# Column order of the attention logits: permuted when they are made instead of when they are transposed in blocks

### What does this kernel compute?

```
# layer 1                                        # layer 3, 4 heads
q, k, v = split_heads(h @ W.T + b)               e = f1[:, :, :, None] + f2[:, :, None, :]
s = einsum('bhqd,bhkd->bhqk', q, k) * scale      e = where(e > 0, e, 0.01 * e)
s = where(adj == 0, -inf, s)                     e = where(adj > 0, e, NEG_INF)
p = softmax(s)                                   p = softmax(e)
out = einsum('bhqk,bhkd->bhqd', p, v)            out = einsum('bhnm,bhmo->bhno', p, Wh)
x = layernorm(x + (concat(out) @ Wo.T + bo))     ...elu, single head, ffn, x = layernorm(x + ...)
```

### What was edited?

The columns of the logits of layers 1 and 3 are made in the order (c, j, s). In layer 1 VectorE writes the keys in that order when it takes them from their bank; in layer 3 the row of `fbc` is made by a matmul with a column-permuted identity, into a permuted view of the bank. The block transposition then reads 512 floats in one run and writes runs of 128. `maximum` and, in part b, `maxima` read the bf16 mask with a step of four elements. The constant `ident_cs` is made once on GpSimd. The table TURNS has other orders for all engines.

```diff
 TURNS = {
-    "sp": "9f 2b 4f 2b 4f 4b 1e",
+    "sp": "9f 2b 5f 2b 3f 4b 1e",
...
+        ident_cs = sb("ident_cs", [P, P])
...
                 for t in range(T):
                     drained(nodes_job(part, b, h, t))
-                    last = turn(job, t * P, whs[:, t, n + 1:n + 2].broadcast_to([P, P]))
+                    column = whs[:, t, n + 1:n + 2].broadcast_to([P, P])
+                    if part == "b":
+                        last = pe.matmul(job.bank[:, :].rearrange("p (c j s) -> p j c s", c=G4, j=T)[:, t], column,
+                                         ident_cs[:, :], start=True, stop=True)
+                    else:
+                        last = turn(job, t * P, column)
...
+            pool.tensor_copy(ident_cs[:, :].rearrange("p (c s) -> p c s", c=G4),
+                             ident[:, :].rearrange("p (s c) -> p c s", c=G4)).then_inc(s_id, 1)
...
+            def in_order(row):
+                return row.rearrange("p (m c) -> p c m", c=G4)
+
+            def by_c(row):
+                return row.rearrange("p (c m) -> p c m", c=G4)
...
-                    dve.tensor_tensor_reduce(z[:, t, :], z[:, t, :], mask[:, t, :], -1.0, 3e38, ALU.add, ALU.min,
+                    zt, masked = z[:, t, :], mask[:, t, :]
+                    if part == "b":
+                        zt, masked = by_c(zt), in_order(masked)
+                    dve.tensor_tensor_reduce(zt, zt, masked, -1.0, 3e38, ALU.add, ALU.min,
...
-                dve.tensor_tensor_reduce(Z["f"][:, g, :], job.bank[:, :], mask[:, t, :], -SCALE, 3e38,
+                dve.tensor_tensor_reduce(by_c(Z["f"][:, g, :]), by_c(job.bank[:, :]), in_order(mask[:, t, :]), -SCALE, 3e38,
...
-                dve.transpose(S[part][:, half, :, tile].rearrange("p c j r -> p j c r"),
-                              Z[part][:, t].rearrange("p (j s c) -> p j c s", j=T, c=G4)
-                              ).then_inc(turned(part, n, t)[0], 1)
+                dve.transpose(S[part][:, half, :, tile].rearrange("p c j r -> p c (j r)"),
+                              by_c(Z[part][:, t])).then_inc(turned(part, n, t)[0], 1)
...
-                            dve.tensor_scalar(qkt[:, 1, m, :], job.bank[:, :], BQK[:, 1, m:m + 1], None,
-                                              ALU.add).then_inc(job.drained, 1)
+                            dve.tensor_scalar(by_c(qkt[:, 1, m, :]), in_order(job.bank[:, :]), BQK[:, 1, m:m + 1], None, ALU.add).then_inc(job.drained, 1)
```

More of the change, by code:

```diff
@@ L399, in _ @@
             pe.wait_ge(s_early, 16 * N_EARLY)
-            pe.wait_ge(s_id, 3)
+            pe.wait_ge(s_id, 4)
             hts = ht[:, :, :].rearrange("p k n -> p (k n)")
@@ L824, in _ @@
             pool.memset(minus_half[:, :], -0.5).then_inc(s_id, 1)
-            pool.wait_ge(s_id, 3)
+            pool.wait_ge(s_id, 2)
+            pool.tensor_copy(ident_cs[:, :].rearrange("p (c s) -> p c s", c=G4),
+                             ident[:, :].rearrange("p (s c) -> p c s", c=G4)).then_inc(s_id, 1)
+            pool.wait_ge(s_id, 4)
             def row(v):
```

### Where does the old version spend its time?

One profiled execution on the slowest core, in us unless ns is written; L12 is line 12 of the kernel. 1 busy time (PEld: TensorE's weight loads), 2 busy tenths in 40 slices (PEclk: granted clock), 3 DMA queues, 4 the chain that ended last, 5 costly groups with the idle time before them and its releaser, 6 DMA issues. The chain is left out here.

```text
span 2751.8 us, 34051 instructions
## 1 busy us (share of the span) xinstructions
PE 2320.5 (84%) x10636; PEld 1495.3 (54%) x10636; DVE 2024.7 (74%) x4497; ACT 1534.3 (56%) x3461; POOL 242.7 (9%) x183
## 2 busy tenths in 40 slices
PE   6478989888898988889898888989898897978766
PEld 4244646556464655656465564646466464644634
DVE  4658597786959788696978869697886959688352
ACT  3336474664747466464746647464664747465432
POOL 0000000010110101011010101001010100101000
PEclk7688999999999999999999999989999999989888
DMA  5415052432515244251524324152432415143010
GB/s 163 96 46 131 23 138 55 100 93 62 123 31 135 57 100 93 62 123 31 138 54 100 92 68 117 41 129 58 100 88 69 116 38 139 46 100 85 23 46 16
DMA packets 231762, 228.65 MB, mean 83 GB/s; under 512 B 26272, under 2 KB 226208, under 8 KB 231200
## 3 DMA queue, kind: packets, MB, share of 16 engines
q1 hardware_dynamic: 231584, 226.48, 34.3%
HBM read 16.66 MB, written 8.39 MB: 9 GB/s over the span
## 5 line engine op out<-in xcount | busy, mean ns | idle before, releaser
L912 DVE STREAM_TRANSPOSE Sf<-Zf 128x512 f32<-128x512 f32 x512 | 534.3, 1092 | 40.8 <-DMA ptf<-Sf 40.0
L552 PE MATMUL b_ring<-ptb,whb 128*128 128x512 f32 x1024 | 473.9, 612 | 36.9 <-issue 32.7
L728 ACT ACTIVATE Zf<-Zf,GQ 128x512 f32<-128x512 f32 x512 | 364.4, 714 | 185.5 <-DVE GQ L902 185.4
L902 DVE CUSTOM_DVE_ANT_0 Zf<-s_ring,mask 128x512 f32<-128x512 f32 x512 | 325.0, 691 | 33.5 <-PE s_ring L568 33.3
L488 PE MATMUL b_ring<-W,xtb 128*128 128x258 f32 x1024 | 296.5, 431 | 54.2 <-DVE pre L970 36.4
L552 PEld LDWEIGHTS b_ring<-ptb,whb 128*128 128x128 f32 x1024 | 194.3, 196 | 258.9 <-issue 250.9
L894 DVE CUSTOM_DVE_ANT_0 Zb<-Zb,mask 128x512 f32<-128x512 f32 x320 | 208.5, 680 | 140.1 <-ACT Zb L709 140.1
L488 PEld LDWEIGHTS b_ring<-W,xtb 128*128 128x128 f32 x1024 | 202.5, 211 | 178.0 <-DVE pre L970 59.8
L694 ACT ACTIVATE whb<-b_ring 128x258 f32<-128x258 f32 x320 | 118.4, 379 | 297.9 <-PE b_ring L498 213.5
L912 DVE STREAM_TRANSPOSE Sb<-Zb 128x512 f32<-128x512 f32 x256 | 266.4, 1106 | 6.1 <-ACT Zb L717 6.1
L568 PE MATMUL s_ring<-qkt 32*128 32x512 f32 x1024 | 157.9, 687 | 107.4 <-DVE GQ L902 105.6
(11 more groups left out here) (121 smaller groups left out, 3614.3 us busy)
## 6 DMA issues: line engine op xcount, KB each, us to landing
ptf<-Sf SPq DMA_DIRECT2D x1024, 128.0 KB, 2.7
ptb<-Sb SPq DMA_DIRECT2D x512, 128.0 KB, 2.7
x_in<-x_dram SPq DMA_DIRECT2D x16, 512.0 KB, 3.6
out_dram<-ob SPq DMA_DIRECT2D x16, 512.0 KB, 2.6
W<-w_dram SPq DMA_DIRECT2D x2, 1024.0 KB, 11.9
Zb<-adj_dram SPq DMA_DIRECT2D x1, 1024.0 KB, 6.5
ht<-w3t_dram SPq DMA_DIRECT2D x1, 1024.0 KB, 7.2
ht<-w4t_dram SPq DMA_DIRECT2D x1, 1024.0 KB, 9.4
```

Of the source, the lines that this page charges most:

```text
L552: last = pe.matmul(job.bank[:, :], whb[:, h % 2, j, k * P:(k + 1) * P], ptb[:, :, :, j, :].rearrange("p a t r -> p t a r"), start=j == 0, ...
L728: act.activation(z, z, ACT.Exp, bias=GQ[:, q % 2, g:g + 1], scale=-1.0, accum_out=zs1[:, t, HG * m + g:HG * m + g + 1]).then_inc(probs["f" ...
L902: dve.tensor_tensor_reduce(Z["f"][:, g, :], job.bank[:, :], mask[:, t, :], -SCALE, 3e38, ALU.add, ALU.min, GQ[:, q % 2, g:g + 1]).then_inc ...
L912: dve.transpose(S[part][:, half, :, tile].rearrange("p c j r -> p j c r"), Z[part][:, t].rearrange("p (j s c) -> p j c s", j=T, c=G4)).the ...
```

### How fast was the old version?

| | before |
|---|---|
| median of 3 runs | 2755.68 us |
| the profiled execution | 2753.54 us, span 2751.8 us |
| TensorE (PE) busy | 2320.5 us, 84% |
| VectorE (DVE) busy | 2024.7 us, 74% |
| ScalarE (ACT) busy | 1534.3 us, 56% |
| mean granted TensorE clock | 0.938 of full speed |
| DMA engines busy (queue q1) | 34.3% |

### What happened to the run time?

Change in run time: -5.0%.

The kernel after the change takes 2618.89 us (median of 4 runs, 2615.55 to 2621.84) against 2756.81 us before: a ratio of 0.950, 95% interval 0.9483 to 0.9516, so 138 us less. The forecast was 2595 us in 2500 to 2700.

The account below looks back on a forecast made before the run. VectorE was taken to set the pace where the change acts, then TensorE's own 140 us to bound the 160 us period. A gain of 10 us per graph, 16 times, made 160 us: 2595 us, range 2500 to 2700.

Parts of the forecast that it names:

- VectorE sets the pace: In the 60 us from 1150 to 1210, VectorE is busy for 57.4 us, TensorE for 46.9 and ScalarE for 44.2.
- the wait that was named for it: TensorE's largest wait, 105.6 us, for VectorE to empty banks of logits; cited as evidence that VectorE sets the pace.
- The stepped mask: Minima of layers 1 and 3: the mask's step is only 8 bytes against 16, so their times stay as they are.
- The strongest way to the other side: Transposition stays slow, stepped mask slows 768 minima by 0.4 us: 310 us more VectorE work, about 2910 us; slower: 0.09.
- How much of VectorE's saving would reach the end: Of 310 us less VectorE work, 10 us of 160 per graph, 16 times: 160 us off the kernel's time.
- the step on what would cap it: After the saving, TensorE's own 140 us bound the period, and DMAs, already at 0.64 to 0.68, must come faster.
- the crowded stretch: Saturated rounds, 1150 to 1210 us: most of the 19 us given back per period, where TensorE idles 13 of 60.
- the little more that was forecast from the clock: TensorE's clock, at 0.87 in one of these stretches, may give a little more; no size was given.

### Why was the prediction right, and where it missed?

**The main cause is the read step of VectorE's block transposition.** With a float every 16 bytes a transposition of 128x512 took 1.09 to 1.11 us; with 512 floats in one run it takes 0.68 to 0.69. The prediction said 0.40 us less for each of 768, 310 us in all; the trace shows 299. With the new column order alone, and the order of the engines' steps as it was, the kernel took 2632.5 us, against 2761.6 before: 129 us of the gain. With the step order alone it took 2786.7 us, slower than before. With only the write made in long runs, and the read still stepped, the transposition stayed at 1.09 us and the kernel at 2759.8 us, a ratio of 0.9992. So the gain needs the read in one run; neither the new step order nor long runs in the write makes it by itself. A read in one run with short runs in the write was not tried. The Trainium skill, "SBUF — State Buffer", section "Specifications (TRN2)", says that the memory has lines of 16 bytes and that a stream needs at least two hits in a line for full bandwidth. The trace agrees on both sides: one float per 16 bytes cost 0.4 us more, and the bf16 mask, one value per 8 bytes and so two in a line, cost nothing.

**That VectorE sets the pace held, but the wait that was named for it is only a small part of what the change took away.** The prediction pointed at TensorE's largest wait, 105.6 us for VectorE to empty the banks of logits. With the new column order alone this wait was still 97.8 us; with the new step order alone it fell to 35.0, in a kernel that was slower. What the short transposition took away were other waits of TensorE for VectorE: with the columns alone TensorE's waits for VectorE fell by 90 us, from 262 to 172 in all, among them that for the reciprocals of layer 3 (RZb) from 36.7 to 14.3, that for the buffer ob from 28.0 to 9.6, and that of a later projection for the same banks of logits from 22.5 to 1.4.

**The stepped mask was free, as forecast.** The masked minimum of layer 1 took 691 ns before and 681 after. The strongest way to the other side, minima slower by 0.4 us and a transposition that stays slow, fell on both of its halves.

**How much of VectorE's saving would reach the end was about right, 160 us forecast and 138 measured, but the step on what would cap it was incomplete, and that the numbers lie so close is in part luck.** The prediction said that TensorE's own 140 us would bound the period of 160 us, and took 10 us per graph, a choice and not a sum; 138 us over 16 graphs is 8.6. It mentioned that the DMAs would have to come faster, but gave this no price. That is the term that was missing. The DMAs move the transposed blocks to the partitions where TensorE uses them. With half of these moves left out, so that half of the blocks keep old data, the kernel took 2539.7 us, 79 us less than after the change and less than the forecast, so TensorE's own work was not yet the bound. VectorE's wait for the DMAs that empty the target of its transposition fell from 83.6 to 11.5 us by it, and TensorE's idle time ahead of the matmuls that use the moved blocks of layer 3 from 70.8 to 12.2. Before the change these were 40.0 and 36.9. VectorE's wait grew with the short transposition (117.1 us with the new columns alone, 35.8 with the new step order alone), so there part of what VectorE gained turned into waiting. TensorE's grew mostly with the step order (63.8 with the order alone, 44.7 with the columns alone). How much of the 79 us was there before the change is open.

**VectorE's busy time fell by 229 us and not by the 299 of the transpositions.** Two other groups account for 55 of the difference: the minimum over logits of layers 0 and 2 went from 85.1 to 113.1 us, and the last scaling and addition of the layer norm from 29.0 to 56.4. They go with the new step order: with the order new and the columns old they took 112.6 and 56.4 us, with the columns new and the order old 85.4 and 28.5. With the columns new and the order old VectorE's busy time fell by 283 us, and the kernel still took 14 us longer than with both changes, so these 55 us do not explain why 138 us came and not 160. How they come about stands in the last section.

**That the saving would come mostly in the crowded stretch, where VectorE was busy for 57 of 60 us, was not tested.** Two thirds of the transpositions, 32 of 48 in a period, lay in that stretch of the kernel before, of layer 1 and of layer 3. What was tested is the layers. With layer 3 put back to its old order, and layer 1 in the new, the kernel took 2667.6 us: two thirds of the transpositions gave 69% of the gain. Those of layer 3 counted nearly as much each.

**Small terms.** Taking the keys out of their bank with a step of four floats was put at 0.4 us for each of 32, 13 us; it cost nothing, 749 ns before and 750 after. The matmuls for the broadcast row of layer 3 were to cost what the transpositions had cost, and that was wrong: one instruction takes the same, 284 ns against 286, but each of 256 transpositions became two matmul instructions, and the row's work on TensorE (with the 64 transpositions of the fifth head) grew from 54.5 to 84.1 us, 30 us that the prediction put at nothing. TensorE's mean granted clock rose from 0.938 to 0.956, and its busy time fell by 31 us in spite of this added work. That fits the little more that was forecast from the clock; no run separates it.

### What carries over to other kernels?

Ask of every VectorE instruction that takes longer than others of its size how many bytes lie between neighbours of its innermost read; if it is one float per 16 bytes of SBUF, as in the block transposition here, try to permute the data where it is made, at an instruction that does not pay for it. Count the instructions there: the keys took their step at 750 ns as before, but the permuted broadcast row needed two matmul instructions in place of one transposition. Put the step on the narrow operand: the bf16 mask with a step of four took its step for nothing. And when an engine becomes faster, look at once for what frees its output buffer, for that wait may be the next to grow: here from 40.0 to 83.6 us. The largest wait of a profile need not be the one that a change shortens.

### What did the runs show of the hardware that was not expected?

**A step that costs 0.4 us in one place costs nothing in another.** The transposition read from SBUF with 16 bytes between floats took 1.09 us against 0.69 (1086 ns also when its write was in long runs), but taking 128x512 floats out of a PSUM bank with the same 16 bytes took 750 ns, as without a step. These are two different instructions, so it is open whether the memory or the instruction makes the difference.

**VectorE stood still behind GpSimd.** The two groups that became longer (the minimum over logits of layers 0 and 2, 85.1 to 113.1 us, and the last step of the layer norm, 29.0 to 56.4) did so almost wholly in a single instruction per graph. The order of time of VectorE, and then of GpSimd, in the kernel after (start, duration, instruction):

```profile
1156.26 2.80 DVE L915 CUSTOM_DVE_ANT_0 Zf<-Zf,mask 128x512 f32<-128x512 f32 x1
...
1158.99 0.68 DVE L990 TENSOR_TENSOR pre<-b_ring,rzbb 128x512 f32<-128x512 f32 x1
...
1200.36 3.66 DVE L1022 SCALAR_TENSOR_TENSOR ob<-ob,RSe,xb 128x256 f32<-128x256 f32 x4
```

```profile
1156.16 2.35 POOL L867 TENSOR_TENSOR ob<-ob,B 128x1024 f32<-128x1024 f32 x1
1158.47 1.63 POOL L848 TENSOR_TENSOR x_in<-x_in,qkt 128x512 f32<-128x512 f32 x1
...
1199.98 2.57 POOL L861 TENSOR_TENSOR xb<-xb,BETA 128x1024 f32<-128x1024 f32 x1
```

A minimum of 0.69 us that begins 0.1 us after a GpSimd addition takes 2.80 us and ends at 1159.06, some 0.55 us after that addition, which ends at 1158.51. Four operations of 0.47 us take 3.66 us in the same way: the first alone takes 2.47. The Trainium skill, "SBUF — State Buffer", section "Who interferes with whom", says that a VectorE instruction with two inputs in SBUF contends with a GpSimd instruction that reads SBUF, and that whoever comes second is blocked. The trace agrees: both of these read two tensors from SBUF, while a multiplication with one input in PSUM, which at 1158.99 began in the middle of a GpSimd addition, took its usual 0.68 us. The new step order causes these two meetings: with it and the old columns the two groups took 112.6 and 56.4 us, with the old order and the new columns 85.4 and 28.5. The old order has one of its own: with it and the new columns the products of line 960, which also read two tensors from SBUF, took 94.5 us, and 77.3 with the new order. No run kept the new order and took GpSimd's additions away, so what the meetings cost the whole kernel is open.
